# A scan's key products in alternate pairs of PSUM banks, and its straight inverses stored first

### What is the reference?

```python
def step(S, inp):
    q_t, k_t, v_t, g_t, b_t = inp
    S = S * jnp.exp(g_t)[..., None, None]
    kv = jnp.einsum('bhk,bhkv->bhv', k_t, S)
    delta = (v_t - kv) * b_t[..., None]
    S = S + k_t[..., :, None] * delta[..., None, :]
    o = jnp.einsum('bhk,bhkv->bhv', q_t, S)
    return (S, o)
_, o = jax.lax.scan(step, S0, (qT, kT, vT, gT, bT))
```

### What was edited?

The key products of a chunk go to two banks instead of four: an even chunk to banks 0 and 1, an odd one to banks 2 and 3. In each bank lie two heads, one of the first half (heads 0 and 1) and one of the second (heads 2 and 3). The first half is made ahead of the next chunk's `turn`, the second half behind it. The wait for `lt_ready` and `at_ready` is for two chunks back instead of one. `lower` and `weights` read and write through a view that follows this layout. The store of the straight inverses waits for the last elimination step instead of the turned copy. The filler ahead of the second pass waits for the last step but one instead of both stores, and has nine matmuls of 512 columns instead of seven. A semaphore `half_ready` is new.

```diff
...
@@ -2446,10 +2446,15 @@
             return S_[:, max(0, c - OWN_FROM), :]
-        def products_of(first):
-            return psum[:, 0:H, first * P:(first + 1) * P]
+        def products_of(c, first):
+            pair = psum[:, 2 * (c % 2):2 * (c % 2) + 2, :].rearrange("p b (a k) -> p a b k", a=2)
+            return pair[:, :, :, first * P:(first + 1) * P]
+        def pairs(ap):
+            return ap.rearrange("p (a b) k -> p a b k", a=2)
         def rows(n, size=BLOCK):
...
@@ -2485,8 +2490,8 @@
         def inverses(eng, part):
             at, slot = held(part)
-            eng.wait_ge(turned[part], 1)
-            for n, t in enumerate((TB, TBt)):
+            for n, (t, done, count) in enumerate(((TB, column_ready, BLOCK - 1), (TBt, turned, 1))):
+                eng.wait_ge(done[part], count)
                 eng.dma_start(M.T_blocks[part, n, 0:blocks(part)],
                               t[at, slot].rearrange("p i k -> p (i k)")).then_inc(T_stored[part], 16)
             eng.wait_ge(T_stored[part], 32)
...
@@ -2728,13 +2733,13 @@
                     dve.wait_ge(kk_ready, c + 1)
                     dve.wait_ge(dec_ready, c + 1)
-                    v.tensor_tensor(Lt[:, c], products_of(0), dec[:, c % 2], ALU.mult).then_inc(lt_ready, 1)
+                    v.tensor_tensor(pairs(Lt[:, c]), products_of(c, 0), pairs(dec[:, c % 2]), ALU.mult).then_inc(lt_ready, 1)
                 def weights(c):
                     dve.wait_ge(kk_ready, c + 1)
                     dve.wait_ge(caus_ready, nth_own(c))
-                    v.tensor_tensor(At[:, c - OWN_FROM], products_of(1), caus[:, c % 2], ALU.mult).then_inc(at_ready, 1)
+                    v.tensor_tensor(pairs(At[:, c - OWN_FROM]), products_of(c, 1), pairs(caus[:, c % 2]), ALU.mult).then_inc(at_ready, 1)
                 def join32a(c):
...
@@ -2876,18 +2881,26 @@
                         pe.wait_ge(dec_ready, c - 1)
                     mm(psum[:, SEG[c % 2], :], M.after[:], flat(gL[:, c % 2]), start=True, stop=True).then_inc(seg_ready, 1)
-                def products(c):
-                    pe.wait_ge(T4_ready, c + 1)
-                    if c >= 1:
-                        pe.wait_ge(lt_ready, c)
-                    if own(c - 1):
-                        pe.wait_ge(at_ready, nth_own(c - 1))
-                    w = 3 * P if own(c) else 2 * P
-                    for h in range(H):
-                        ins = mm(psum[:, h, 0:w - P], KT[rows(h), c % 2, 0:P], KT[rows(h), c % 2, P:w], start=True, stop=True)
-                    ins.then_inc(kk_ready, 1)
+                def products(c, second):
+                    if not second:
+                        pe.wait_ge(T4_ready, c + 1)
+                        if c >= 2:
+                            pe.wait_ge(lt_ready, c - 1)
+                        if own(c - 2):
+                            pe.wait_ge(at_ready, nth_own(c - 2))
+                    else:
+                        pe.wait_ge(half_ready, c + 1)
+                    w, at = (3 * P if own(c) else 2 * P), 2 * P * second
+                    for n in range(2):
+                        h = 2 * second + n
+                        ins = mm(psum[:, 2 * (c % 2) + n, at:at + w - P], KT[rows(h), c % 2, 0:P], KT[rows(h), c % 2, P:w],
+                                 start=True, stop=True)
+                    ins.then_inc(kk_ready if second else half_ready, 1)
                 def joins32(ca, cb):
...
@@ -3016,10 +3029,12 @@
                     ins.then_inc(enc_ready, 1)
                 for c in range(TILES + 1):
+                    if c >= 1:
+                        products(c - 1, 0)
                     if c < TILES:
                         turn(c)
                     if c >= 1:
-                        products(c - 1)
+                        products(c - 1, 1)
                 pe.wait_ge(lt_ready, TILES)
                 pe.wait_ge(at_ready, OWN_TILES)
...
@@ -3030,8 +3045,8 @@
                     for k in range(n):
                         mm(psum[:, UNREAD, 0:w], M.after[:], flat(gL[:, 0])[:, 0:w], start=True, stop=True)
-                pe.wait_ge(T_stored[0], 32)
-                keep_busy(7, 4 * P)
+                pe.wait_ge(column_ready[0], BLOCK - 2)
+                keep_busy(9, 4 * P)
                 for t in range(TILES + 10):
                     joins64(t - 2, t - 3)
                     if t < 6:
```

More of the change, by code:

```diff
@@ L2337, in delta_scan @@
         S_, spread = sb("state", [P, OWN_TILES, VD]), sb("state_spread", [P, 2, VAL])
-        (scaled, scaled_r, scaled_a, kt_ready, kt_a, gl_ready, t4_ready, T4_ready, seg_ready, dec_ready, kk_ready, lt_ready,
+        (scaled, scaled_r, scaled_a, kt_ready, kt_a, gl_ready, t4_ready, T4_ready, seg_ready, dec_ready, kk_ready, half_ready, lt_ready,
          caus_ready, at_ready, zeroed, eye_zero, L_stored, L_loaded, outer_ready0, outer_ready1,
@@ L2344, in delta_scan @@
          root_steps, r_ready, o2_ready, ot_ready, oT_ready, enc_ready) = (sem(n) for n in (
-            "scaled scaled_r scaled_a kt_ready kt_a gl_ready t4_ready T4_ready seg_ready dec_ready kk_ready lt_ready "
+            "scaled scaled_r scaled_a kt_ready kt_a gl_ready t4_ready T4_ready seg_ready dec_ready kk_ready half_ready lt_ready "
             "caus_ready at_ready zeroed eye_zero L_stored L_loaded outer_ready0 outer_ready1 "
```

### Where does the old version spend its time?

One profiled execution on the slowest core, in us unless ns is written; L12 is line 12 of the kernel. 1 busy time (PEld: TensorE's weight loads), 2 busy tenths in 40 slices (PEclk: granted clock), 3 DMA queues, 4 the chain that ended last, 5 costly groups with the idle time before them and its releaser, 6 DMA issues. The chain is left out here.

```text
span 822.5 us, 12489 instructions; the slowest of 8 cores (807.9 to 822.5 us)
## 1 busy us (share of the span) xinstructions
PE 580.1 (71%) x3974; PEld 454.9 (55%) x3974; DVE 494.8 (60%) x1294; ACT 376.4 (46%) x941; POOL 302.0 (37%) x400
## 2 busy tenths in 40 slices
PE   0795789999779452979999363352872499954797
PEld 0674578888666431668888322232330177843575
DVE  3699666777568862334545737667559333454586
ACT  1274567667337200334555253462338343414874
POOL 1375211100068653230032372234643883033530
PEclk9997999999959655789999755575777699985898
DMA  3380010100000002111221010000021412024121
GB/s 91 82 234 15 2 27 27 39 2 0 2 4 3 0 34 65 38 61 49 69 75 46 27 42 4 0 1 0 14 49 41 94 57 47 3 76 129 27 49 41
DMA packets 63826, 34.27 MB, mean 42 GB/s; under 512 B 29450, under 2 KB 59538, under 8 KB 63506
## 3 DMA queue, kind: packets, MB, share of 16 engines
q1 hardware_dynamic: 59172, 28.46, 13.3%
q0 software_dynamic: 2048, 4.20, 1.8%
q10 hardware_dynamic: 2544, 0.83, 0.4%
HBM read 21.88 MB, written 11.58 MB: 41 GB/s over the span
## 5 line engine op out<-in xcount | busy, mean ns | idle before, releaser
L621 DVE TENSOR_TENSOR attn_pTl<-psum,expert_parts 128x512 fp32r<-128x512 f32 x64 | 42.3, 683 | 29.4 <-ACT expert_parts L724 29.4
L1184 POOL DMA_INDIRECT gd_k<-slot_out,kept_slot x32 | 31.8, 995 | 70.6 <-DMA slot_out<-moe_y 44.4
L724 ACT ACTIVATE expert_parts<-psum 128x512 fp32r<-128x512 f32 x64 | 37.2, 601 | 27.7 <-PE psum L793 26.8
L714 ACT ACTIVATE gd_k<-psum,attn_neg_bias 128x512 f32<-128x512 f32 x64 | 43.2, 687 | 14.0 <-DVE attn_neg_bias L615 14.0
L1407 DVE TENSOR_TENSOR moe_hl<-psum,moe_hh 128x512 fp32r<-128x512 f32 x46 | 31.7, 689 | 26.8 <-ACT moe_hh L1590 20.3
L1503 POOL DMA_INDIRECT slot_rows<-gd_k,kept_slot x32 | 31.0, 968 | 44.7 <-DVE moe_y L1416 29.6
L1701 PE MATMUL psum<-expert_parts,moe_hh 128*128 x184 | 45.8, 326 | 0.6 <-DVE moe_hl L1407 0.6
L1590 ACT ACTIVATE moe_hh<-psum 128x512 fp32r<-128x512 f32 x46 | 27.5, 597 | 37.3 <-PE psum L1689 34.8
L611 DVE TENSOR_REDUCE attn_chunk_max<-psum 128x1 f32<-128x512 f32 x64 | 41.1, 679 | 1.1 <-PE psum L76 1.1
L481 ACT ACTIVATE mix_side<-psum,mix_coef 128x128 f32<-128x128 f32 x128 | 36.4, 372 | 11.6 <-PE psum L76 11.6
L1703 PE MATMUL psum<-expert_parts,moe_hl 128*128 x184 | 41.3, 225 | 0.0
(11 more groups left out here) (462 smaller groups left out, 1926.5 us busy)
## 6 DMA issues: line engine op xcount, KB each, us to landing
slot_rows<-mix_nothing SPq DMA_DIRECT2D x2, 1472.0 KB, 11.0
slot_out<-moe_y SPq DMA_DIRECT2D x46, 64.0 KB
moe_xs<-slot_rows SPq DMA_DIRECT2D x10, 256.0 KB
attn_staged<-in_L_ffn_w_dram SPq DMA_DIRECT2D x8, 256.0 KB, 3.0
gd_expert_w<-in_L_ffn_w_dram SPq DMA_DIRECT2D x2, 1024.0 KB, 7.1
gd_expert_w<-in_L_ffn_w_dram SPq DMA_DIRECT2D x8, 256.0 KB, 6.9
ffn_coef_rows<-coef_scratch SPq DMA_DIRECT2D x8, 256.0 KB, 5.0
X<-in_x_dram SPq DMA_DIRECT2D x4, 256.0 KB, 7.2
```

Source lines behind the costliest of these rows:

```text
L621: nc.vector.tensor_tensor(turned(pTl, i, c), four(TB[c % 2]), turned(pTh, i, c).bitcast(F32), ALU.subtract)\
L714: nc.scalar.activation(prob[:, c * 512:(c + 1) * 512], psum[:, c, :], ACT.Exp, bias=nbias[:, i % 2:i % 2 + 1], scale=SCALE, accum_out=rsum ...
L724: nc.scalar.activation(turned(pTh, i, c), four(TB[c % 2]), ACT.Copy).then_inc(ph_ready, 1)
L1184: self.nc.gpsimd.indirect_dma_start(self.gathered[:, t, k, :], None, self.A["slot_out"][h], bass.IndirectOffsetOnAxis(ap=self.kept.slot[:, ...
```

### How long did it take before?

| what | value |
|---|---|
| time, median of 3 runs | 824.2 us (816.72, 831.52, 824.20) |
| the profiled execution | 824.25 us, span 822.5 us on core 1, the slowest |
| spans of the other seven cores | 807.9 to 812.8 us |
| busy over the span, core 1 | TensorE 580.1, VectorE 494.8, ScalarE 376.4, GpSimd 302.0 us |
| 582 to 604 us: decays and products | TensorE 18.10, VectorE 12.24 us busy, granted clock 0.84 |
| 604 to 631 us: elimination with products between | TensorE 13.78, VectorE 21.43 us, 0.79 |
| 631 to 645 us: elimination alone | TensorE 0.00, VectorE 13.00 us, 0.50 |
| 649.5 to 700 us: joins and scan | TensorE 50.20, VectorE 16.17 us, 0.96 |

### What did the forecast say?

The prediction took a chain through VectorE's key products, memory trips, elimination and TensorE's joins to bound the scan's first half. It summed 2.7 + 0.4 + 0.9 = 4.0 us, 824.2 to 820.2 us, and forecast 820 us, between 812 and 827.

### What happened to the run time?

Run time went up by 2.0%.

The changed kernel takes 836.44 us in the median of 7 runs, the kernel before 822.6 us in 7 runs beside it. The ratio is 1.0196 with a 95% interval of 1.0154 to 1.0238: slower by 1.5 to 2.4%, some 16 us.

A forecast was written before the change was run, and what follows sets the result against it.

The forecast's parts named there:

- VectorE's two waits for key products: Scan's first half: waits of 1.84 us (chunk 7) and 1.28 us (chunk 10) should go, 2.7 us kept.
- The straight inverses stored first: Second part of the blocks: the turned copy's store, 0.38 us behind the straight one, would go first: 0.4 us.
- The earlier filler: Ahead of the first joins: started during the elimination, it ends before the inverses land; TensorE's first eight chunks gain about 2 us.
- Chunk 8 waits for the second part's inverses: Ninth chunk: inverses land at 684.8 us, the filler there ended at 685.68, so only 0.9 us counts.
- So only 0.9 us of those 2 us count; the second part's chain then sets the end: At the ninth chunk: 0.9 us of the earlier filler's gain enters the sum; the second part's inverses set the end.
- The way to slower that was named: First chunks' joins and loop: split products and a gap behind the earlier filler lower TensorE's clock; some 7 us, 827 us.

### Why was the prediction wrong?

The main cause of the loss: the change brings TensorE to chunk 8 earlier than the second part's inverses, it stands still there for 0.95 to 2.65 us, and on five of eight cores the granted clock then drops from 1.00 to 0.50 for some 55 us, so that the scan takes 70 to 71 us from there instead of 47.3. With three more filler matmuls in the stop and all else of the change kept, the kernel took 820.85 us, level with the kernel before (ratio 0.9998); with the filler of the kernel before cut so that such a stop arose, that kernel took 837.08 us (ratio 1.0224).

Point by point, in times counted from VectorE's first product of chunk 0 (medians of the eight cores of the profiled executions, where no core is named):

- VectorE's two waits for key products, ahead of chunks 7 and 10, whose going was said to be worth 2.7 us: right in kind, over-sized. GpSimd's elimination of the second part starts at 49.9 instead of 51.5 us, 1.6 us earlier. The 1.84 and 1.28 us of those waits were read from one core; on two others of the kernel before the first was 0.63 us. In the changed kernel the second is still 0.91 us on core 1, and the first still 1.86 us on core 3, with TensorE at a granted clock of 0.50 and 0.64 in the stretches around it. That points to the clock as well as the banks behind these waits; no run separates the two.
- The straight inverses stored first, said to be worth 0.4 us: under-sized. From the turned copy's end to the first load of what was stored, core 1 took 4.0 us before (644.92 to 648.93) and 2.9 us after (639.13 to 642.02). The prediction had counted SyncE's issue alone; the turned copy's transfer, no longer issued right behind the straight one, took 2.8 instead of 3.6 us to land as well.
- The earlier filler, said to bring the first eight chunks about 2 us on its own: right. With the old filler put back into the changed kernel the first joins come at 72.2 us, with the change as it is at 69.6 us, before it at 75.4 us.
- Chunk 8 waits for the second part's inverses, so that only part of the gain counts: right in kind, but that its size came out is luck. Chunk 8's last inverses land 2.6 us earlier (1.5 us of it by the turned copy's end), not the 3.1 us forecast. Before, the median landing (101.4) and the median start of chunk 8's joins (103.1) lay 1.7 us apart, not 0.9: of the pair of loads issued at 681.76 us the prediction took the second, 682.27, but the first is the last that chunk 8 needs, and the second is for chunk 12. By the first, the same estimate gives 681.76 + 2.5 = 684.3 us and a slack of 1.4 us on core 1. The two errors largely cancel: chunk 8's joins start at 98.9 instead of 103.1 us, and where the clock holds the scan ends at 145.1 to 146.7 us instead of 150.3, about the 4.0 us that were forecast.
- The step that failed is the one behind it, "So only 0.9 us of those 2 us count; the second part's chain then sets the end": it took TensorE's wait for that chain as free. The filler ahead of chunk 8 had covered that landing, and TensorE coming 2 us forward by the filler, against 0.9 us of slack, already meant that it would run dry by about 1.1 us. TensorE came 5.7 us forward, and the stop is 1.4 us in the median of the cores. The stop followed from the forecast, its price was put at nothing, and it was 22.8 to 23.4 us on each of the cores that fell.
- The way to slower that was named, a gap behind the earlier filler with the lower clock at 7 us, had the right mechanism in the wrong place and far too small. The stop behind that filler, ahead of the first joins, is 0 to 0.79 us and the clock held through it on all eight cores. The one that mattered lies a stage later, and costs a core 22.8 us or more, not 7.

The page "TensorE: Matmul & The Clock Gate" of the Trainium skill, in its section "HAM oscillation — how this bites in real kernels", describes matmul groups that wait for a transfer and find TensorE throttled when they go on. The trace agrees on the fall, though not for every such wait: on core 1 it follows 1.57 us of waiting for a transfer, while core 7 kept 1.00 behind 1.01 us.

What the split products and the early store are worth in the total stays open: with three more filler matmuls in the stop the scan ended at 147.6 us against 150.3, but the measured time could not be told from that of the kernel before.

### What carries over to other kernels?

When a change brings TensorE to a waiting point earlier, work out for each later waiting point whether the other side comes forward as much; where it doesn't, a filler that just covered the wait no longer does and has to grow; here three more matmuls were enough. Price a new stop of TensorE by what the stage behind it takes at the lower clock, not by its own length: here 1.57 us cost 22.8, with 70.1 us for 47.3. And look at all cores and several executions, since the time is the slowest core's and one core that falls is enough.

### What did the hardware show that I had not expected?

- The same length of stop does not always end the same way. Of 24 stops ahead of chunk 8 in three profiled executions (the change as it is, the kernel before with its filler cut, and the kernel before with the earlier filler), 15 were followed by 0.50 and 9 by 1.00. Stops of 1.33 and 1.45 us were followed by 0.50, stops of 1.45, 1.60 and 1.90 us on other cores by 1.00. Ahead of the first joins, stops of up to 1.44 us left the clock at 1.00 on every core of the change as it is and of the kernel with the earlier filler. What decides between the two stays open.
- The clock did not soon come back while TensorE worked on. On core 1 of the changed kernel it stayed at 0.50 from 680 to 730 us, with TensorE's records busy for all of that time, while in the kernel before it had come up to 1.00 within the filler's 8.95 us. It came back between 730 and 735 us, behind the first matmuls of more than 128 columns since the filler (at 729.69 us); whether these brought it back no run shows. On other cores the same matmuls kept a clock of 1.00 that was there when they began. The page "TensorE: Matmul & The Clock Gate" of the Trainium skill, in "A second HAM failure mode: psum-queue depth-cycling", has short idles between matmul groups that make the clock go to and fro. From 680 to 730 us this trace shows neither: no idles in the records, and a clock that stayed down.
